# Selective-scan layer on eight cores: the sum over states copied out of PSUM by ScalarE and gated on GpSimd, decays four ahead, w_x in a ring of two

**Profile.** How to read it: one execution, slowest core, us unless ns; L and a number is a source line. 1 busy time by engine, 2 the same in 40 slices (tenths; PEclk the granted TensorE clock), 3 DMA queues, 4 the chain that set the end, 5 groups by cost and what they waited for, 6 DMA issues and landing times.

```text
span 1997.9 us, 34458 instructions; the slowest of 8 cores (1989.2 to 1997.9 us)
## 1 busy us (share of the span) xinstructions
PE 1424.0 (71%) x9057; PEld 736.2 (37%) x9057; DVE 1717.9 (86%) x1631; ACT 1319.9 (66%) x2337; POOL 1014.3 (51%) x855
## 2 busy tenths in 40 slices
PE   1666667776876777777876777777977667667665
PEld 1233333333444433334443433334443333333322
DVE  2615798888899999999999999999999999999933
ACT  1336868888767777777777777777766666556512
POOL 2032248888455767778355767777341432432002
PEclk9888889999888888898988898888978788787678
DMA  9144545566543443354623443454602211111021
GB/s 171 21 53 63 113 73 86 87 93 112 99 74 57 66 76 59 63 88 76 110 48 56 67 75 59 69 87 70 93 17 43 56 36 38 32 41 30 17 66 64
DMA packets 103629, 134.97 MB, mean 68 GB/s; under 512 B 41620, under 2 KB 66452, under 8 KB 103444
## 3 DMA queue, kind: packets, MB, share of 16 engines
q0 software_dynamic: 34992, 73.84, 28.1%
q1 hardware_dynamic: 68452, 58.93, 10.6%
HBM read 181.40 MB, written 25.17 MB: 103 GB/s over the span
## 4 chain that ended last, share of the span: by engine, by line
DVE 31%; PE 22%; ACT 18%; issue 18%; POOL 6%; DMA 3%; DVEq 1%; ACTq 1%; SPq 0%; POOLq 0%
DVE hl L1194 20%; ACT da L971 7%; PE psX L708 5%; PE psG L637 5%; DVE hm L1206 4%; PE psG L624 4%; PE psY L724 3%; DVE st L1140 3%; ACT L971 2%; DVE cacc L1176 2%; DVE ygs L1215 2%; PE psG L664 1%; POOL cacc L452 1%; PE psG L691 1%; PE psG L677 1%
## 5 line engine op out<-in xcount | busy, mean ns | idle before, releaser
L971 ACT ACTIVATE da<-dtt,pa 128x512 f32<-128x512 f32 x1024 | 723.0, 720 | 430.4 <-DVE hl L1194 428.0
L1194 DVE TENSOR_TENSOR_SCAN hl<-da,hcol,psX 128x512 bf16<-128x512 f32 x768 | 927.0, 1260 | 40.2 <-ACT da L971 20.8
L708 PE MATMUL psX<-diagB,wT 128*128 128x128 bf16 x4096 | 452.3, 241 | 417.2 <-DVE hl L1194 397.9
L708 PEld LDWEIGHTS psX<-diagB,wT 128*128 128x128 bf16 x4096 | 312.5, 107 | 701.4 <-issue 625.3
L724 PE MATMUL psY<-hm,ident_sb 128*128 128x512 bf16 x1024 | 454.5, 445 | 2.8 <-DVE hl L1194 2.8
L1194 DVE TENSOR_TENSOR_SCAN hl<-da,psX 128x512 bf16<-128x512 f32 x256 | 293.9, 1201 | 106.2 <-PE psX L708 66.2
L1206 DVE TENSOR_TENSOR hm<-hl,crep 128x2048 bf16<-128x2048 bf16 x256 | 345.9, 1351 | 0.2 <-DVE hl L1194 0.2
L430 POOL TENSOR_TENSOR dtt<-dtt,sp 128x512 f32<-128x512 f32 x64 | 82.2, 1285 | 339.5 <-ACT sp L960 322.7
L624 PE MATMUL psG<-hT,win 128*128 128x512 bf16 x896 | 237.0, 412 | 15.8 <-DMA win<-w_in 9.1
L452 POOL TENSOR_TENSOR cacc<-cacc,lnb 128x512 f32<-128x512 f32 x144 | 206.7, 1435 | 21.4
L449 POOL TENSOR_SCALAR lnb<-craw,wcol 128x512 f32<-128x512 f32 x144 | 132.7, 922 | 24.7 <-POOL cacc L452 16.7
(11 more groups left out here) (118 smaller groups left out, 1681.7 us busy)
## 6 DMA issues: line engine op xcount, KB each, us to landing
win<-w_in POOLq DMA_DIRECT2D x112, 256.0 KB, 7.3
wxr<-w_x POOLq DMA_DIRECT2D x32, 512.0 KB
wdt<-w_dt POOLq DMA_DIRECT2D x64, 256.0 KB, 6.5
xr<-x SPq DMA_DIRECT2D x21, 512.0 KB, 7.5
d_sz<-zst SPq DMA_DIRECT2D x64, 128.0 KB, 2.9
szl<-d_sz SPq DMA_DIRECT2D x64, 128.0 KB, 3.5
d_yg<-ygs SPq DMA_DIRECT2D x64, 128.0 KB, 2.5
ygl<-d_yg SPq DMA_DIRECT2D x14, 512.0 KB, 6.3
```

The costliest lines, as they stand in the source:

```text
L708: mm = e.matmul(psX[g % NX][:, q * 128:(q + 1) * 128], wT[:, p * CH + q * 128:p * CH + (q + 1) * 128], diagB[:, s * CH + q * 128:s * CH + ...
L971: e.activation(da[:, b:b + CH], dtt[:, p * CH:(p + 1) * CH], AF.Exp, scale=pa[:, it * 16 + s:it * 16 + s + 1]).then_inc(ac_da.sem, ac_da.u ...
L1194: e.tensor_tensor_scan(hl[:, q * CH:(q + 1) * CH], da[:, b:b + CH], psX[g % NX][:, 0:CH], init, ALU.mult, ALU.add).then_inc(v_ss.sem, v_ss ...
```

**Old kernel.**

- time, median of 3 runs: 2001.93 us (1999.63 to 2003.4)
- the profiled execution's own time: 1999.41 us
- its span on the slowest core: 1997.9 us
- spans of the 8 cores: 1989.2 to 1997.9 us
- VectorE (DVE) busy: 1717.9 us, 86% of the span
- TensorE (PE) matmuls busy: 1424.0 us, 71%
- ScalarE (ACT) busy: 1319.9 us, 66%
- GpSimd (POOL) busy: 1014.3 us, 51%

**Task.**

```python
# --- layer 0 (sandwich) ---
x = x + _layernorm(_L0_attn_ref(_layernorm(x, axis=-1), ...), axis=-1)
x = x + _layernorm(_L0_ffn_ref(_layernorm(x, axis=-1), ...), axis=-1)

# _L0_attn_ref
xz = inputs @ W_in
x, z = jnp.split(xz, 2, axis=-1)
x = depthwise_causal_conv(x, conv_w, width 4) + conv_b
x = jax.nn.silu(x)
x_dbl = x @ W_x
dt_in, Bm, Cm = jnp.split(x_dbl, [D_MODEL, D_MODEL + D_STATE], axis=-1)
dt = jax.nn.softplus(dt_in @ W_dt + b_dt)
A = -jnp.exp(A_log)
# for every channel and each of its 16 states, token after token:
#   state = exp(dt * A) * state + dt * B * x
# y = sum over the states of state * C, plus x
y = _selective_scan(x, dt, A, Bm, Cm, D)
y = y * jax.nn.silu(z)
return y @ W_out

# _L0_ffn_ref
idx = jnp.argmax(jax.nn.log_softmax(logits) + gumbel)
out = jnp.einsum('btd,de->bte', x, W[idx]) + b[idx]
```

**Patch.**

- The product of the state sum with silu(z) leaves VectorE. ScalarE copies the sum from `psY` to a buffer `yc` in SBUF (`ac_ycopy`, step 6), and GpSimd multiplies `yc` by `szl` into `ygs` (`pool_gate`, step 6, ahead of `pool_dtw`). The store of `ygs` is issued in step 10 and not 9.
- Decays have four buffers, not three, and are issued four steps ahead.
- The matmul that turns dt*u is issued in step 10 and not 9, its copy in step 11 and not 10.
- The ring for w_x has two buffers, not three. In chunk 0, blocks 2 to 5 of w_x go to the space of `weff`, which is not yet in use, so six blocks are loaded ahead. In later chunks a block of `psG<-ub,wxr` comes every five steps and not every three, from tile 12 on.

```diff
...
 NX = 3
 NHL = 8
 GW = 4
-NWX = 3
+NWX = 2
+NDA = 4
 LAG = 6
 
 
...
         wbc = sb("wbc", [128, 512], BF16)
         win = sb("win", [128, 3 * 1024], BF16)
         wdt = sb("wdt", [128, 2 * 1024], BF16)
-        da = sb("da", [128, 3 * CH], F32)
+        da = sb("da", [128, NDA * CH], F32)
         dtt = sb("dtt", [128, 2 * CH], F32)
         sp = sb("sp", [128, CH], F32)
         wv = sb("wv", [128, 2 * CH], BF16)
...
         craw = sb("craw", [128, CH + 4], F32)
         cacc = sb("cacc", [128, 2 * CH], F32)
         zst = sb("zst", [128, 2 * CH], BF16)
+        yc = sb("yc", [128, CH], F32)
         szl = sb("szl", [128, 2 * CH], BF16)
         ygs = sb("ygs", [128, 2 * CH], BF16)
         ygl = sb("ygl", [128, 2048], BF16)
...
         ld_win0 = [sig(f"ld_win0{i}", 16) for i in range(8)]
         ld_win = [sig(f"ld_win{i}", 16) for i in range(3)]
         ld_wdt = [sig(f"ld_wdt{i}", 16) for i in range(2)]
-        ld_wx = [sig(f"ld_wx{i}", 16) for i in range(NWX)]
+        ld_wx = [sig(f"ld_wx{i}", 16) for i in range(NWX + 4)]
         ld_wbc = sig("ld_wbc", 16)
         ld_wo = sig("ld_wo", 16)
         ld_weff = sig("ld_weff", 16)
...
         po_dt = sig("po_dt")
         po_tail = sig("po_tail")
         po_ln = sig("po_ln")
+        po_gate = sig("po_gate")
 
         ac_set = sig("ac_set")
         ac_ln = sig("ac_ln")
...
         ac_da = sig("ac_da")
         ac_silu = sig("ac_silu")
         ac_carry = sig("ac_carry")
+        ac_y = sig("ac_y")
 
         v_set = sig("v_set")
         v_ln = sig("v_ln")
...
 
             return v_tail if c == LASTC else po_tail
 
+        def wx_of(c, d):
+
+            if c == 0 and 2 <= d < 6:
+                return weff[:, (d - 2) * 2048:(d - 1) * 2048], d
+            return wxr[:, (d % NWX) * 2048:(d % NWX + 1) * 2048], d % NWX
+
+        def wx_before(c, d):
+
+            if c == 0:
+                return (0, d - 6) if d >= 6 else None
+            return (c, d - NWX) if d >= NWX else (c - 1, 8 - NWX + d)
+
         def ygl_of(c, lt):
 
             if c == LASTC and lt % 2 == 1:
...
             c, it = n // 16, n % 16
             e.wait_ge(st_z[p].sem, st_z[p].of(n))
             if n >= 2:
-                e.wait_ge(v_ss.sem, v_ss.of("gate", n - 2))
+                e.wait_ge(po_gate.sem, po_gate.of(n - 2))
             e.dma_start(out=szl[:, p * CH:(p + 1) * CH], in_=d_sz[it][:, c * CH:(c + 1) * CH]).then_inc(
                 ld_sz[p].sem, ld_sz[p].up(n))
 
         def sync_yg(e, n):
             p = n % 2
             c, it = n // 16, n % 16
-            e.wait_ge(v_ss.sem, v_ss.of("gate", n))
+            e.wait_ge(po_gate.sem, po_gate.of(n))
             e.dma_start(out=d_yg[it][:, c * CH:(c + 1) * CH], in_=ygs[:, p * CH:(p + 1) * CH]).then_inc(
                 st_yg[p].sem, st_yg[p].up(n))
 
...
         def sync_between(e, c, it, s):
             n = c * NT + it
             g = G(c, it, s)
-            if s == LAG + 3 and n > 0:
+            if s == LAG + 4 and n > 0:
                 sync_yg(e, n - 1)
             if s == LAG + 5:
                 sync_sz_load(e, n)
...
 
         def pool_wx(e, c, d):
 
-            n = c * 8 + d
-            p = n % NWX
-            if n >= NWX:
-                e.wait_ge(pe_g.sem, pe_g.of("xp", *divmod(n - NWX, 8)))
-            e.dma_start(out=wxr[:, p * 2048:(p + 1) * 2048], in_=dw_x[:, d, :]).then_inc(
-                ld_wx[p].sem, ld_wx[p].up(c, d))
+            dst, p = wx_of(c, d)
+            if wx_before(c, d):
+                e.wait_ge(pe_g.sem, pe_g.of("xp", *wx_before(c, d)))
+            e.dma_start(out=dst, in_=dw_x[:, d, :]).then_inc(ld_wx[p].sem, ld_wx[p].up(c, d))
 
         def pool_diag(e, c, s):
 
...
             e.dma_start(out=wr[:, k * 1024:(k + 1) * 1024], in_=dw_out[:, k, :]).then_inc(ld_wo.sem, ld_wo.up("all"))
 
         def pool_weff(e, d):
+            if d == 0:
+                e.wait_ge(pe_g.sem, pe_g.of("xp", 0, 5))
             e.indirect_dma_start(weff[:, d * 1024:(d + 1) * 1024], None, dffn_w,
                                  bass.IndirectOffsetOnAxis(ap=offs[:, d:d + 1], axis=0)).then_inc(
                                      ld_weff.sem, ld_weff.up("all"))
 
+        def pool_gate(e, n):
+            p = n % 2
+            e.wait_ge(ac_y.sem, ac_y.of(n))
+            e.wait_ge(ld_sz[p].sem, ld_sz[p].of(n))
+            if n >= 2:
+                e.wait_ge(st_yg[p].sem, st_yg[p].of(n - 2))
+            e.tensor_tensor(ygs[:, p * CH:(p + 1) * CH], yc[:, 0:CH], szl[:, p * CH:(p + 1) * CH], ALU.mult).then_inc(
+                po_gate.sem, po_gate.up(n))
+
         def pool_between(e, c, it, s):
             n = c * NT + it
             g = G(c, it, s)
+            if s == 6 and n > 0:
+                pool_gate(e, n - 1)
             if it < 15 and s == 6:
                 pool_dtw(e, n + 1)
             if it == 15 and s == 7 and c < LASTC:
...
                 if k % 2 == 0:
                     pool_conv(e, C, k // 2)
             if c < LASTC:
-                if it in (9, 10, 11) and s == 0:
+                if it in (9, 10) and s == 0:
                     pool_wx(e, c + 1, it - 9)
-                if it == 12 and s in (9, 12, 15):
-                    pool_wx(e, c + 1, 3 + (s - 9) // 3)
-                if it == 13 and s in (5, 8):
-                    pool_wx(e, c + 1, 6 + (s - 5) // 3)
+                o = (it - 12) * 16 + s - 9
+                if o >= 0 and o % 5 == 0 and o // 5 + 2 < 8:
+                    pool_wx(e, c + 1, o // 5 + 2)
                 if c == 0 and 2 <= it < 10 and s in (8, 14):
                     pool_wout(e, (it - 2) * 2 + (s - 8) // 6)
                 if c == 0 and 10 <= it < 14 and s in (6, 13):
...
                 e.dma_start(out=wr[:, i * 2048:(i + 1) * 2048].rearrange("p (n d) -> p n d", n=2),
                             in_=dw_in[:, 2 * i:2 * i + 2, :]).then_inc(ld_win0[i].sem, ld_win0[i].up(0))
             e.dma_start(out=wbc[:], in_=dw_bc).then_inc(ld_wbc.sem, ld_wbc.up("bc"))
-            for d in range(NWX):
+            for d in range(6):
                 pool_wx(e, 0, d)
             pool_wdt(e, 0)
             pool_wdt(e, 1)
...
             e.wait_ge(ld_id.sem, ld_id.of("id"))
             e.wait_ge(ac_g.sem, ac_g.of("bc", 0))
             for s in range(NS):
-                if s % 2 == 0 and NWX <= s // 2 + 2 < 8:
-                    pool_wx(e, 0, s // 2 + 2)
+                if s in (4, 8):
+                    pool_wx(e, 0, 5 + s // 4)
                 pool_diag(e, 0, s)
             pool_dtw(e, 0)
             for g in range(NG):
                 pool_between(e, *cis(g))
+            pool_gate(e, NC * NT - 1)
             for lt in range(5):
                 if lt < 4:
                     pool_x2(e, LASTC, lt)
...
 
         def pe_xp(e, c, d, half):
 
-            p = (c * 8 + d) % NWX
+            w, p = wx_of(c, d)
             if half == 0:
                 e.wait_ge(ld_wx[p].sem, ld_wx[p].of(c, d))
                 e.wait_ge(ac_silu.sem, ac_silu.of(c, 15))
                 pe_open(e, "xp", c, d)
             ps = bank_of[("xp", c, d)]
             for j in range(half * 8, half * 8 + 8):
-                mm = e.matmul(ps[:, 0:CH], wxr[:, p * 2048 + j * 128:p * 2048 + (j + 1) * 128], uslot(c, j),
+                mm = e.matmul(ps[:, 0:CH], w[:, j * 128:(j + 1) * 128], uslot(c, j),
                               start=(j == 0), stop=(j == 15))
             if half == 1:
                 mm.then_inc(pe_g.sem, pe_g.up("xp", c, d))
...
             w = g // GW
             o = (g % (2 * GW)) * CH
             if s == 0 and n >= 2:
-                e.wait_ge(v_ss.sem, v_ss.of("gate", n - 2))
+                e.wait_ge(ac_y.sem, ac_y.of(n - 2))
             if g % GW == 0:
                 e.wait_ge(v_cm.sem, v_cm.of(w))
             e.matmul(ps[:, 0:CH], ident[:], hm[:, o:o + CH], start=(s == 0), stop=False).then_inc(
...
         def pe_between(e, c, it, s):
             n = c * NT + it
             g = G(c, it, s)
-            if it < 15 and s == 9:
+            if it < 15 and s == 10:
                 pe_wt(e, n + 1)
             if it == 15 and s == 10 and c < LASTC:
                 pe_wt(e, n + 1)
...
             if c < LASTC:
                 if G(c, it, s) in xz_time:
                     pe_xz(e, *xz_time[G(c, it, s)])
-                if it == 12 and s in (7, 8, 10, 11, 13, 14):
-                    pe_xp(e, c + 1, (s - 7) // 3, (s - 7) % 3)
-                if it == 13 and s in (3, 4, 6, 7, 9, 10, 12, 13):
-                    pe_xp(e, c + 1, 3 + (s - 3) // 3, (s - 3) % 3)
-                if it == 14 and s in (2, 3):
-                    pe_xp(e, c + 1, 7, s - 2)
-                if it == 14 and s in (5, 6, 7, 8):
-                    pe_bc(e, c + 1, s - 5)
+                for h in range(2):
+                    o = (it - 12) * 16 + s - 7 - h
+                    if o >= 0 and o % 5 == 0 and o // 5 < 8:
+                        pe_xp(e, c + 1, o // 5, h)
```

(47 more changed lines are left out.)

**Predicted.** VectorE was taken as the main loop's bound (busy 283.25 of 300 us). Terms -43 + 5 + 3 + 4 + 1 - 17 = -47 us, cut to -42 us for newly uncovered waits: 1960 us, range 1938 to 1992.

**Effect.** Run time went up by 1.3%.

The changed kernel takes 2027.71 us (median of 4 runs, 2024.59 to 2029.68), the kernel before 2001.32 us (4 runs). The ratio is 1.013, 95% interval 1.0112 to 1.0147. The profiled execution has a span of 2028.1 us against 1997.9 us. In some executions of these kernels half of the cores have a lower TensorE clock and the time is 1 to 2.5% longer; the ratios leave these executions out, the medians don't.

The account below looks back on a forecast made before the run.

Parts of the forecast that it names:

- VectorE is the bound and the gates lie on its path: -43 us: Main loop: 64 gates cost VectorE 0.681 us each between scans; taking 63 off its path gives about -43 us.
- Copy and product fall into idle time, except for 5 us in the 8 tiles with convolution and 3 us for a late dt*u: ScalarE copies and GpSimd products mostly fit idle time; +5 us where GpSimd convolves for chunk 1, +3 us for TensorE.
- A third of the waits for decays saved by a fourth buffer: -17 us: VectorE's 43 waits for decays average 1.2 us; a fourth decay buffer saves a third of them, -17 us.
- Products by C slowed by 4 us: The products of the states by C may be slowed by a busier GpSimd: +4 us, a guess.
- The w_x changes count as zero: The changes to the w_x ring and its loads were counted as zero.
- The last gate adds 1 us at the end: The last gate becomes copy and product on the path: +1 us.
- The strongest other way: GpSimd, waiting in order for the copy ahead of dt*u and the convolution, becomes the bound: about 2038 us; no chance given.
- +96 us for the order: In the 2038 us case: 4 us more in each of the 24 or so tiles with much GpSimd work.
- -60 us for the rest: In the 2038 us case: the -60 us set against the +96 us.

Follow-up runs that it names:

- the order that gave 2030 us: Kernel before with only the product's move to GpSimd (ScalarE copy in bf16 into ygs), run in step 6 ahead of dt: 2030.17 us, ratio 1.0127.
- the order that gave 1990 us: Kernel before with only the product's move to GpSimd (bf16 copy into ygs), run behind dt, dt*u and the norm of step 7: 1990.46 us, ratio 0.993.

**Why the prediction was wrong: the order on GpSimd was counted as 8 us and cost 71 us.**

The forecast was 1960 us, 2% faster, in a range of 1938 to 1992 us; the kernel took 2027.7 us, 1.3% slower than the 2001.3 us before.

**Main cause.** On GpSimd the new product of the state sum with silu(z) stands ahead of dt and dt*u of the next tile, and it waits for a copy that ScalarE makes in step 6. GpSimd runs in program order, so dt, dt*u and all GpSimd work behind them come later. The convolution for the next chunk is part of that work. TensorE, in program order too, stands at the transposes of dt*u and of the normed data and makes no dt*u*B for the coming states, and VectorE's scans run dry. With the product moved behind dt, dt*u and the norm, and not one operation more or less, the kernel took 1956.9 us: 71 us less. With the product only behind dt and dt*u, ahead of the norm, it took 1958.8 us, so these two coming first is what counts. The trace agrees: the waits of VectorE's scans for TensorE and for decays add up to 188.7 us in the changed kernel and 120.3 us with the product behind all three, 68 us less beside the 71 us.

The lateness alone isn't enough, though: the 71 us lie in chunks 0 to 2, where GpSimd convolves for the next chunk (452.6, 462.6 and 447.0 us against 428.2, 432.9 and 428.3 us). Chunk 3, without a convolution, took 405.0 and 406.7 us, although dt started there 5.1 us after the softplus in the one and 0.15 us in the other (means).

The page "PSUM — Partial Sum Buffer" of the Trainium skill, section "Engine vs sequencer instructions", says that the queues of ScalarE, VectorE and GpSimd are strictly first in, first out. The changed kernel's trace agrees: in chunk 1, tile 2 GpSimd was free at 690.56 us and the softplus ready at 685.09 us, yet dt started at 693.22 us, after the wait for the copy and the product.

Step by step:

- *VectorE is the bound and the gates lie on its path: -43 us.* Right in kind, a little large. The prediction counted the 63 products on VectorE's path (the gates) at their recorded time. In the kernel before the next scan starts 0.60 us after the gate does (1018.75 against 1018.15 in the rows below), not 0.681 us, as one operation begins before the last one's end is recorded. 63 times 0.60 us are 38 us, and less than half of them came back as time, as shown below.

```profile
1017.03 1.20 DVE L1206 TENSOR_TENSOR hm<-hl,crep 128x2048 bf16<-128x2048 bf16 x1
1018.15 0.69 DVE L1215 TENSOR_TENSOR ygs<-psY,szl 128x512 bf16<-128x512 f32 x1
1018.75 4.79 DVE L1194 TENSOR_TENSOR_SCAN hl<-da,hcol,psX 128x512 bf16<-128x512 f32 x4
```

- *Copy and product fall into idle time, except for 5 us in the 8 tiles with convolution and 3 us for a late dt*u.* This is the step that failed. GpSimd did have 107 us to spare in a stretch of 300, and the product fitted: it cost 80.4 us of busy time. But idle time ahead of an instruction isn't free to be used if the new work starts later than the old work could. GpSimd used to wait for the softplus and then make dt, a median of 0.15 us later; now 427.4 us of its idle time end with the copy, and dt comes 6.1 us after the softplus. The 5 and 3 us of the prediction were 71 us, by what the other order gave back. TensorE's waits for l rose from 7.6 to 41.4 us and those for dt*u from 3.4 to 26.7 us between 300 and 1900 us. The prediction looked for this in 8 tiles of chunk 0; 23.1 of the 30.2 us came in chunks 1 to 3.
- *A third of the waits for decays saved by a fourth buffer: -17 us.* Right in kind and too small. With the product on VectorE and the rest of the change kept, the kernel took 1973.7 us; with the w_x changes alone 2000.4 us. The fourth buffer and the later turn of dt*u together are thus worth 27 us, and the waits for decays over the span fell from 60.4 to 15.3 us. Which of the two gave how much wasn't tried apart; in chunk 3 the scans of the kernel before had no wait for a decay to save.
- *Products by C slowed by 4 us.* Too small: they took 361.4 us instead of 345.9 us, 15.5 us more. That doesn't explain the loss: with the move of the product alone they took a mean of 1380 ns in the order that gave 2030 us, and 1432 ns in the order that gave 1990 us. Nor is a busier GpSimd the whole reason for it: with the product back on VectorE and the rest of the change kept, GpSimd was busy 1017.3 us as before (1014.3 us) and they still took 357.1 us. What slowed them there stays open.
- *The w_x changes count as zero.* Right: alone they gave 2000.4 us, ratio 0.9987 (0.9965 to 1.0009).
- *The last gate adds 1 us at the end.* About right: from the last scan to the end it was 96.3 us instead of 94.8 us.
- *The strongest other way: GpSimd, made to wait in order for the copy, becomes the bound, 2038 us.* The prediction named the mechanism and didn't take it for its forecast. GpSimd was never the bound by busy time (1094.0 of 2028.1 us); its order was. That 2038 us comes near 2027.7 us is in part luck, as both of its terms were too large: +96 us for the order, measured 71 us, and -60 us for the rest, where the kernel with the product behind was 44 us faster than the one before.

From the traces, the kernel before to the changed one: -38 us of gates, +15.5 us of slower products by C, +45 us more waits of the scans for TensorE and ScalarE (143.7 to 188.7 us), +2 us at the two ends are +24.5 us of the 30.2 us. The other 6 us aren't put down to anything. Also open is how much of the 71 us goes by dt*u itself and how much by the convolution and the loads that stand behind it on GpSimd. That chunk 3 lost nothing speaks for what stands behind it. So does ScalarE's wait for the convolution, all of it in chunk 0: 37.2 us in the changed kernel and 12.9 us with the product behind. But no run moved the two apart.

Even in the good order the move is worth less than the 38 us that it frees: 1956.9 us against 1973.7 us with the product on VectorE, 17 us, and alone 1990.5 us against 2002.1 us, 12 us. In part a faster VectorE runs into its other waits sooner, as its waits for TensorE show: 101.7 us against 86.3 us. In part its products by C pay. In chunk 3 they took 86.6 us with the silu(z) product on GpSimd and 77.9 us with it on VectorE, in the two kernels of 1956.9 and 1973.7 us. These 8.7 us are nearly all that the chunk's gates gave back (16 times 0.60 us), and the chunk took 406.7 and 407.6 us. Over the whole span the products by C go the other way, 352.5 us against 357.1 us, so this isn't the whole account. Nor is the forecast borne out by the 1956.9 us, near as it is to 1960 us: of these 44 us, 27 come from the decays four ahead and the later turn, and 17 from the move.

**What to carry to other kernels.**

Spare time on an engine is no licence to put work there: ask at which place in its program the work stands, what it waits for, when that comes, and who waits for what stands behind it. Work whose result nobody needs soon goes behind work that another engine waits for, however short it is; here the same instructions in another order were worth 71 us. The order cost nothing in the last chunk, where GpSimd had little else to do, so look at the stretches where the engine that takes the work is busy. When a change has several parts, run each alone: the decays four ahead and the later turn were a gain of 27 us that the order of one product hid.

**What was not expected of the hardware.**

In these traces an operation of GpSimd that began during a product by C of VectorE took almost twice as long. In the changed kernel the product with silu(z) began at 637.26 us, 0.06 us after a product by C, and took 2.15 us; in the tile at 692.10 us, where only scans ran, it took 1.16 us.

```profile
637.20 1.20 DVE L1240 TENSOR_TENSOR hm<-hl,crep 128x2048 bf16<-128x2048 bf16 x1
637.26 2.15 POOL L539 TENSOR_TENSOR ygs<-yc,szl 128x512 bf16<-128x512 f32 x1 [12.76 <-ACT yc L1047]
```

The page "SBUF — State Buffer" of the Trainium skill, section "Who interferes with whom", says that a VectorE instruction with two inputs in SBUF contends with a GpSimd instruction that reads SBUF, that the shared ports are an exclusive lock, and that the order of issue decides who blocks. The trace agrees: the product by C has both inputs in SBUF and kept its 1.20 us, and GpSimd's took 1.0 us longer. The other way round, the product by C at 705.51 us took 2.01 us while the convolution was running on GpSimd.

The late dt met the products by C in the same way. In the changed kernel 28 of its 64 operations began during one and took a mean of 2.24 us; in the kernel before none took over 1.66 us. Before, then after (ns min/median/max):

```profile
L430 POOL TENSOR_TENSOR dtt<-dtt,sp x64: 1252/1270/1653, 159.1 to 1866.0; 128x512 f32<-128x512 f32 x64
L444 POOL TENSOR_TENSOR dtt<-dtt,sp x64: 1252/1278/2250, 159.6 to 1899.0; 128x512 f32<-128x512 f32 x64
```

That is part of the lateness: with the product behind, the mean of dt was back at 1302 ns.
